# Choosing the block of a lookup by a product of block digits in PSUM and one maximum, with ScalarE and the node loads rearranged

## The diff under test

The bits of the block number of `src`, as plus or minus 2^50, and a constant row become the left operand of a further matmul, against the digits of the 49 block numbers (50 columns with one of padding). It comes first in each PSUM accumulation of a lookup: its sum is zero in the block wanted and at most -2^51 elsewhere. One maximum over PSUM then gives the value, so that the comparison, the product and the sum of VectorE go; each column takes four matmuls in place of three, on 50 columns a value in place of 49, and each batch loads six rows of digits. In `peaks` of the first convolution ScalarE scales the one-hot in place of VectorE. All stores of the first gather go to GpSimd's queue. The zeroing of `row_starts`, which rode on the gather's stores, goes to `leaders` and the first `tile_maxima`, in ScalarE's queue. In `messages` the first product of the next batch is put between the carry and the scan. The node loads of `convolved` and of the final stage run in the same block as the work on them, which waits for seven loads at a time.

```diff
-KEPT_EARLY = (TURNS * 3 // 4, TURNS * 16 // 25)
-EXP_AFTER = (TURNS * 16 // 25, TURNS * 11 // 25)
-assert TURNS - KEPT_EARLY[0] <= EXP_AFTER[1]
+KEPT_EARLY = (-1, TURNS * 16 // 25)
+EXP_AFTER = (0, TURNS * 11 // 25)
...
+        blk_rows = dram("blk_rows", [DIGITS + 1, NBE], BF16)
...
+        blk_digits = sb("blk_digits", [DIGITS + 1, 2, NBE], BF16)
...
+                    sp.wait_ge(blk_ready, DIGITS + 1)
+                    sp.dma_start(blk_rows, blk_dig[:, :, :].rearrange("a k n -> a (k n)").rearrange("a (k n) -> a k n", n=NBE)).then_inc(blk_moved, 16)
+                    sp.wait_ge(blk_moved, 16)
+                    for k in range(2):
+                        sp.dma_start(blk_digits[:, k], blk_rows).then_inc(blk_moved, 16)
...
+                    then(dve.tensor_copy(blk_i[:, 0], iota[0:1, 0:NBE]))
+                    for k in range(DIGITS):
+                        then(dve.tensor_scalar(blk_i[:, 1], blk_i[:, 0], 1 << k, None, ALU.bitwise_and))
+                        dve.tensor_scalar(blk_dig[:, k], blk_i[:, 1], 2.0 * SIGN / (1 << k), -SIGN, ALU.mult, ALU.add).then_inc(blk_ready, 1)
+                        dve.wait_ge(blk_ready, k + 1)
+                    dve.memset(blk_dig[:, DIGITS], -float(DIGITS) * SIGN).then_inc(blk_ready, 1)
...
+                    if b < RING and early < 0:
+                        pass
+                    elif b - RING <= early * RING:
                         pool.wait_ge(kept[r], 16 * (b // RING) + 16)
                     else:
                         pool.wait_ge(kept_late[r], 16 * late_count(b - RING, early))
                     for t in range(BT):
                         pool.indirect_dma_start(got[:, r, t], None, table, bass.IndirectOffsetOnAxis(
                             ap=src_i[:, b * BT + t:b * BT + t + 1], axis=0)).then_inc(gathered[r], 16)
-                    if b > early * RING + 1:
+                    if b > max(early * RING + 1, 0):
...
+                if half is not None:
+                    @block.scalar
+                    def _(act):
+                        blank = row_starts.rearrange("(p t) f -> p t f", p=P)
+
+                        def clear(b, r, turn):
+                            act.wait_ge(pairs, b * 2 + (2 * RING + 2))
+                            act.dma_start(blank[:, bass.ds(b * BT + half * HB, HB), :],
+                                          zero[:, :].rearrange("p (t f) -> p t f", f=D)).then_inc(cleared, 16)
+
+                        over_batches(act, clear)
...
-                tile_maxima(block, over, n, "l", lane_max, True)
+                tile_maxima(block, over, n, "l", lane_max, True, 0)
...
+                if fresh:
+                    @block.scalar
+                    def _(act):
+                        def scaled(b, r, turn):
+                            act.wait_ge(hot_ready, b + 1)
+                            act.activation(hot_big[:, r % 2], hot_blk[r % 2][:, :, :], ACT.Copy, scale=BIG).then_inc(big_ready, 1)
+
+                        over_batches(act, scaled)
...
-                        dve.tensor_scalar(hot_big[:, k], hot_blk[k][:, :, :], BIG, None, ALU.mult).then_inc(val_ready, 1)
+                        if not fresh:
+                            dve.tensor_scalar(hot_big[:, k], hot_blk[k][:, :, :], BIG, None, ALU.mult).then_inc(big_ready, 1)
...
-                hot_blk = sb(f"x_blk{tag}", [P, 2, BT, NBE], BF16, c)
-                picked = sb(f"picked{tag}", [P, 2, HB, count, NB], F32, c)
+                left = sb(f"x_left{tag}", [DIGITS + 1, RING, BT * P], BF16, c)
...
+                    for r in range(RING):
+                        sp.dma_start(left[DIGITS:DIGITS + 1, r], const_rows[4:5, :]).then_inc(sign_in, 16)
+
                     def load(b, r):
                         own = bass.ds(b * (BT * P), BT * P)
+                        sp.dma_start(left[0:DIGITS, r], dig_rows[7:BITS, own]).then_inc(left_in[r], 16)
...
-                        onehot_rows(dve, hot_blk[:, k], blk_pair, b, NBE, numbers).then_inc(hot_ready, 1)
 
                     def choose(b, r):
                         k = r % 2
-                        dve.wait_ge(hot_ready, b + 1)
                         for j in range(2):
                             dve.wait_ge(found_ready, b * 2 + (j + 5))
-                            dve.wait_ge(summed, b * 2 + (j + 1))
-                            dve.tensor_tensor(picked[:, j], fp[k * 2 + j][:, :, 0:wide].rearrange("p t (a n) -> p t a n", a=count),
-                                              hot_blk[:, k, j * HB:(j + 1) * HB, 0:NB].unsqueeze(2).to_broadcast([P, HB, count, NB]),
-                                              ALU.mult).then_inc(picked_ready, 1)
-                        for j in range(2):
-                            dve.wait_ge(picked_ready, b * 2 + (j + 5))
-                            dve.tensor_reduce(found[:, bass.ds(b * BT + j * HB, HB), :], picked[:, j], AX.X,
-                                              ALU.add).then_inc(summed, 1)
+                            dve.tensor_reduce(found[:, bass.ds(b * BT + j * HB, HB), :],
+                                              fp[k * 2 + j][:, :, 0:wide].rearrange("p t (a n) -> p t a n", a=count), AX.X,
+                                              ALU.max).then_inc(summed, 1)
...
+                        pe.wait_ge(left_in[r], 16 * turn)
                         for j in range(2):
-                            pe.wait_ge(picked_ready, b * 2 + (j + 1))
+                            pe.wait_ge(summed, b * 2 + (j + 1))
                             for t in range(HB):
+                                own = slice((j * HB + t) * P, (j * HB + t + 1) * P)
+                                pe.matmul(fp[k * 2 + j][:, t, 0:wide], left[:, r, own],
+                                          blk_digits[:, 0:count].rearrange("k a n -> k (a n)"), start=True, stop=False)
                                 for part in range(3):
                                     last = pe.matmul(fp[k * 2 + j][:, t, 0:wide],
                                                      hot_t[:, r, (j * HB + t) * P:(j * HB + t + 1) * P],
-                                                     value_parts[:, part], start=part == 0, stop=part == 2)
+                                                     value_parts[:, part], start=False, stop=part == 2)
...
-                tile_maxima(block, over, n + 2, tag, top)
+                tile_maxima(block, over, n + 2, tag, top, False, None if tag else 1)
...
-                    def batch(b, r, turn, since):
-                        k = r % 2
+                    def vectors(b, r, turn, since):
                         dve.wait_ge(loaded[r], 32 * turn)
                         dve.wait_ge(scanned, b + 2)
-                        w = share[:, bass.ds(b * BT - since * BT, BT)]
-                        dve.tensor_tensor(msg[:, k, 0:D + 1].rearrange("p f t -> p t f"), back[:, r, :, 0:D + 1],
-                                          bcast(w, [P, BT, D + 1]), ALU.mult).then_inc(msg_ready, 1)
-                        dve.tensor_tensor(msg[:, k, D + 1:M].rearrange("p f t -> p t f"), att[:, r],
-                                          bcast(w, [P, BT, R]), ALU.mult).then_inc(msg_ready, 1)
+                        dve.tensor_tensor(msg[:, r % 2, 0:D + 1].rearrange("p f t -> p t f"), back[:, r, :, 0:D + 1],
+                                          bcast(share[:, bass.ds(b * BT - since * BT, BT)], [P, BT, D + 1]),
+                                          ALU.mult).then_inc(msg_ready, 1)
+
+                    def attributes(b, r, since):
+                        dve.tensor_tensor(msg[:, r % 2, D + 1:M].rearrange("p f t -> p t f"), att[:, r],
+                                          bcast(share[:, bass.ds(b * BT - since * BT, BT)], [P, BT, R]),
+                                          ALU.mult).then_inc(msg_ready, 1)
+
+                    def carry(b, k):
                         dve.wait_ge(msg_ready, b * 2 + 2)
                         dve.wait_ge(scanned, b + 3)
                         dve.scalar_tensor_tensor(msg[:, k, :, 0], run[:, 1 - k, :, BT - 1], cont[:, bass.ds(b * BT, 1)],
                                                  msg[:, k, :, 0], ALU.mult, ALU.add).then_inc(carried, 1)
+
+                    def prefix(b, k):
                         dve.wait_ge(carried, b + 1)
                         dve.wait_ge(same_ready, b + 1)
                         dve.wait_ge(copied, b + 1)
...
+                                b, since = i * RING + u, low * RING + 1
+                                carry(i * RING + (u - 1), (u - 1) % 2)
+                                vectors(b, u % RING, i + (u // RING + 1), since)
+                                prefix(i * RING + (u - 1), (u - 1) % 2)
+                                attributes(b, u % RING, since)
...
-        def node_rows(tag, source, dest):
-            with phase() as c:
-                fetched = lasting(f"r_fe{tag}")
-                with nc.Block() as block:
```

(136 more changed lines are left out.)

## The computation

```python
def _kgconv(x, src, dst, e, W, b, ai_w, ai_b, aj_w, aj_b, ew_w, ew_b):
    x = x @ W.T + b
    x_i = x[dst]
    x_j = x[src]
    alpha = x_i @ ai_w.T + ai_b + (x_j @ aj_w.T + aj_b) + (e @ ew_w.T + ew_b)
    alpha = jax.nn.leaky_relu(alpha, NEG_SLOPE)
    m = jax.ops.segment_max(alpha, src, num_segments=N_NODES)
    ex = jnp.exp(alpha - m[src])
    s = jax.ops.segment_sum(ex, src, num_segments=N_NODES)
    alpha = ex / (s[src] + 1e-16)
    msg = alpha * (x_j + e)
    out = jax.ops.segment_sum(msg, dst, num_segments=N_NODES)
    return jax.nn.relu(out)
...
# after both convolutions
h_e = relu(concat([x_i, x_j - x_i]) @ W1 + b1)
edge_messages = h_e @ W2 + b2
out = segment_max(edge_messages, dst)
```

## The kernel as it stood

| what | value |
|---|---|
| time, median of 3 (lowest to highest) | 7781.74 us (7779.99 to 7786.81) |
| the profiled execution: own time, span | 7775.78 us, 7773.7 us |
| busy: PE, PEld, DVE, ACT, POOL | 3649.7, 2987.9, 5641.1, 1130.2, 5068.3 us |
| granted clock of TensorE, mean | 0.68 of full speed |
| DVE busy in the first convolution's two-value lookups, 1690 to 1820 us | 130.0 of 130 us |
| DVE busy in `messages`, 5070 to 5200 us | 123.4 of 130 us |
| highest DMA rate in a stretch of 130 us | 333 GB/s, at a share of 0.95 |
| gather of the first convolution: last indirect DMA issued | between 2640 and 2660 us |
| `messages` of the first convolution: last scans | between 3000 and 3010 us |
| idle of DVE ahead of `messages`: scan, carry, first product | 7.0, 44.1, 24.0 us in both convolutions together |
| GpSimd busy with the 49 node loads of the second `convolved` | 46.3 us |
| final stage: three operations on `f_agg`, at the end of the chain | 3.4 us each |

### Its profile

One profiled execution on the slowest core, in us unless ns is written; L12 is line 12 of the kernel. 1 busy time (PEld: TensorE's weight loads), 2 busy tenths in 40 slices (PEclk: granted clock), 3 DMA queues, 4 the chain that ended last, 5 costly groups with the idle time before them and its releaser, 6 DMA issues. The chain is left out here.

```text
span 7773.7 us, 151479 instructions
## 1 busy us (share of the span) xinstructions
PE 3649.7 (47%) x48110; PEld 2987.9 (38%) x48110; DVE 5641.1 (73%) x9242; ACT 1130.2 (15%) x1269; POOL 5068.3 (65%) x5224
## 2 busy tenths in 40 slices
PE   7967977766563000596755563000333333333331
PEld 7845656666463000465655453000222222222221
DVE  2868999999899995399999899995134444444442
ACT  0000000000003774000000003774011111111110
POOL 0057777788777402577776777776277777777775
PEclk9999976677887555558899896555555555555555
DMA  5034455788888974247765888995123333333332
GB/s 194 0 60 125 132 176 196 246 291 274 288 280 282 316 276 165 49 132 222 224 182 157 273 281 280 329 327 197 28 74 79 78 79 79 79 79 79 79 79 53
DMA packets 627958, 1324.58 MB, mean 170 GB/s; under 512 B 181951, under 2 KB 286949, under 8 KB 624667
## 3 DMA queue, kind: packets, MB, share of 16 engines
q1 hardware_dynamic: 342938, 910.93, 35.3%
q0 software_dynamic: 174048, 205.59, 13.3%
q10 hardware_dynamic: 110880, 207.04, 7.3%
HBM read 822.14 MB, written 500.89 MB: 170 GB/s over the span
## 5 line engine op out<-in xcount | busy, mean ns | idle before, releaser
L613 POOL DMA_INDIRECT got<-table,src_i x3232 | 3214.0, 994 | 1021.6 <-issue 984.8
L1621 POOL DMA_INDIRECT e_got<-b_table,e_index x1616 | 1525.3, 944 | 499.9 <-issue 400.8
L1658 DVE TENSOR_TENSOR e_pre<-e_a,e_got 128x256 f32<-128x256 f32 x404 | 172.7, 427 | 1098.0 <-DMA e_got<-b_table,e_index 1079.7
L1704 PE MATMUL e_tp<-ident,e_pre 128*128 128x128 f32 x808 | 277.4, 447 | 1143.1 <-DVE e_pre L1658 1143.1
L1075 PE MATMUL fp<-pp,x_t 128*128 128x98 bf16 x9696 | 540.0, 222 | 338.2 <-DVE x_t L1032 171.4
L1401 DVE TENSOR_TENSOR_SCAN s_run<-s_same,msg 128x1552 f32<-128x1552 bf16 x202 | 684.1, 3387 | 7.0
L1365 ACT ACTIVATE acc<-s_run 128x1552 f32<-128x1552 f32 x202 | 602.6, 2983 | 349.8 <-DVE s_run L1401 327.6
L1075 PEld LDWEIGHTS fp<-pp,x_t 128*128 128x128 bf16 x9696 | 508.5, 106 | 369.6 <-issue 193.4
L1704 PEld LDWEIGHTS e_tp<-ident,e_pre 128*128 128x128 f32 x808 | 117.0, 204 | 1217.7 <-issue 654.2
L1256 PE MATMUL segps<-ident,last 128*97 128x128 f32 x2 | 1.0, 501 | 1237.4 <-PEq L137 1237.4
L1713 PE MATMUL e_mp<-w_sb,e_hid 64*128 64x64 f32 x3232 | 452.5, 430 | 222.2 <-ACT e_hid L1730 161.7
(11 more groups left out here) (268 smaller groups left out, 7852.1 us busy)
## 6 DMA issues: line engine op xcount, KB each, us to landing
rows<-acc SPq DMA_DIRECT2D x202, 776.0 KB, 3.9
s_back<-flow SPq DMA_DIRECT2D x202, 528.0 KB
u_lo<-edge_hots SPq DMA_DIRECT2D x202, 512.0 KB
x_ti<-lane_hots SPq DMA_DIRECT2D x202, 512.0 KB
flow<-got ACTq DMA_DIRECT2D x138, 528.0 KB
got<-table,src_i POOLq DMA_INDIRECT x3232
row_starts<-zero ACTq DMA_DIRECT2D x202, 256.0 KB
edge_hots<-g_lo SPq DMA_DIRECT2D x101, 512.0 KB
```

The source lines that it names most:

```text
L613: pool.indirect_dma_start(got[:, r, t], None, table, bass.IndirectOffsetOnAxis(ap=src_i[:, b * BT + t:b * BT + t + 1], axis=0)).then_inc(g ...
L1621: pool.indirect_dma_start(got[:, u, t], None, b_table, bass.IndirectOffsetOnAxis(ap=index[:, u, t:t + 1], axis=0)).then_inc(gathered[u], 16)
```

## Expected

VectorE paces the changed stages, the gather also holds the second convolution, and DMA and TensorE limit the lookups. Gains 70 + 10 + 35 + 5 + 37 + 64 + 12 - 5 = 228 us give 7550 us, between 7455 and 7650.

## Timing with the edit

Run time went up by 19.8%.

The changed kernel takes 9322.53 us (median, 9320.52 to 9323.8) against 7781.57 us before: ratio 1.1979, 95% interval [1.1958, 1.1999]. It is 1541 us slower.

What follows compares the result with a forecast made beforehand.

Steps and rivals of the forecast that it cites:

- the term of 63 ns: Lookups: PE's 63 ns a matmul makes 64 matmuls 4.0 us a batch; 3.95 us was taken.
- The rival of the prediction: Lookups bound by TensorE at half clock, over 6 us a batch against 4.65, some 8000 us; chance of slower 0.05.
- The second convolution: Held also by its gather, messages ending just behind; VectorE's savings mostly lost, only 37 us counted.
- The rest of the change: Terms outside lookups and gather wait: scaling 35, messages 5, node loads 64, final stage 12, less 5 us.
- the gather's wait: Second convolution: GpSimd's single wait of 36.8 us, counted as 37 us gained since the exponential comes earlier.
- The node loads: Two convolutions: loads cost VectorE 219 us of waiting; overlapping saves about 32 us each, 64.
- the scaling on ScalarE: Scaling moved from VectorE: frees 101 x 0.417 = 42 us, of which 35 counted.
- The DMA limit: First convolution's lookups: DMA share already 0.88 at 288 GB/s, about 1.05 MB a batch; 3.95 us a batch taken, 70 us gained.

## Review

### Why the prediction was wrong

The forecast was 7550 us, 3% faster; the kernel took 9322.5, 20% slower.

**The main cause.** The digits product uses 7 rows of TensorE's array, the three products after it 128, and the change puts the two in turn, column by column. At each change from 7 to 128 rows or back the next weight load starts late, 0.19 us after the digits product has started, where it came 0.01 us after it with equal rows: a column of four matmuls took 0.56 us where the four alone are 0.33 us at the 1.2 GHz level, so about 0.11 us for each of 32 changes a batch. And TensorE's granted clock stayed at 0.50 through all four lookup passes, although it was busy without a break. Together a batch of two-value lookups took 8.95 us, against 4.65 us before in the first convolution and 4.01 us in the second (32.4 batches in 130 us), and one of inverse lookups 6.17 us against 2.36. Over 101 batches the four passes come to some 3050 us against some 1350 before (estimates from these batches); with the 138 us taken off that the rest of the change wins by itself, that is nearly the 1541 us lost. With the digits product filled up with rows of zeros to 128, a batch took 2.85 us in the second convolution, and the kernel 7440.2 us in place of 9322.5: the mixed rows, with the low clock that came with them, cost 1882 us.

**The step that failed.** The prediction costed the fourth matmul as one more of the same, 63 ns each, 64 of them 4.0 us a batch. That price was read from a stream in which every matmul had 128 rows; with 7 and 128 rows in turn the batch measured 8.95 us. The changes of rows were a term that the sum did not have. The diff showed the operand of 7 rows, and the profile before held the price: in `peaks` a product of 1 row and 392 columns comes ahead of products of 128 rows, with four changes a batch, and at a granted clock of 1.00 the kernel before shows

```profile
1203.63 0.33 PE L950 MATMUL gp<-mb,one 1*128 1x392 bf16 x1
1203.89 0.20 PE L953 MATMUL gp<-g_big,g_lo 128*128 128x49 bf16 x1
```

that is 0.26 us from one start to the next, where 392 columns at the 44.5 ns for 100 are 0.17 (an estimate from the run with zeros): 0.09 us for the change. With equal rows the term of 63 ns was even pessimistic: 44.5 ns a matmul at full clock, and the kernel ended at 7440.2 us, 15 us under the forecast's range.

The Trainium skill, "TensorEngine Tiling (Array Packing)", section "Key Properties", has a line that bears on it: "Mode switching requires drain: Changing tiling mode (not just tile) drains the TensorE"; the section before it lists tilings of 32 and of 64 rows, and 128 rows as no row tiling. The traces fit that: 7 against 128 rows left 0.11 us at each change, 96 against 128 rows 2.5 ns (7439.6 us, 2.93 us a batch). That a product of 7 rows puts the array into another tiling mode is not shown by any run.

**Change of rows or thin matmul.** With the eight digits products of a half batch put together ahead of the 24 others, thin as they were, the kernel took 7561.5 us; a batch took 3.27 us in the second convolution, and eight thin products followed one another as fast as those of 128 rows. So the 28 changes that went held nearly all of the loss, with the clock that came back in part.

**The rival of the prediction.** The slower case that the prediction named, lookups bound by TensorE at half clock, had the right engine and the right clock, at a chance of 0.05 and with some 8000 us. It was sized without the changes of rows. At 1.2 GHz 64 matmuls of 83 ns are 5.3 us; the 32 changes make the other 3.6 us of the 8.95. Nor would the clock alone have saved the change: 2.85 us and 32 changes at the 0.10 us measured at full clock are some 6.1 us (an estimate), still above 4.65.

**The clock.** Before, the lookups ran at a granted clock of 0.79 to 1.00 with TensorE busy 58 to 66% of the time. In the changed kernel it was 0.50 in the pause ahead of the lookups and did not rise in 900 us of unbroken work. With 128 rows throughout it was 0.50 in the same pause too (1430 to 1450 us), but 1.00 in the unbroken work from 1455 us on. What held it down was not isolated from the changes of rows: with four changes a batch it rose in the two-value lookups and stayed at 0.50 in the inverse ones.

**The second convolution.** It was forecast to be held by its gather, with 37 us to win. With the rows made equal that held: from first to last issue the gather took 2065 us, against 2120 before, and `messages` ran dry behind it (VectorE busy 47.3 of 130 us from 4940 to 5070 us). In the changed kernel it was beside the point, since the lookups were so late that the gather itself stood still for 564.8 us.

**The rest of the change.** With the old lookups put back the rest won 138 us, where the prediction counted 111 beside the 37 of the gather's wait. That wait was still there in that run (40.8 us), so the 37 us belong to faster lookups. The node loads cut VectorE's waiting in the two `convolved` stages by 219.1 - 139.6 = 80 us, where 64 were counted; the scaling on ScalarE cut a batch of `peaks` from 4.35 us (179 to 180 VectorE operations in 130 us, six a batch) to 4.04 (161, five a batch), 31 us where 35 were counted.

**The DMA limit.** The forecast capped the first lookups at 3.95 us a batch, by TensorE's 4.0 us and by a DMA share that stood at 0.88 with 288 GB/s. With equal rows they ran at 3.30 us and 372 GB/s at a share of 1.01, with TensorE busy 117.8 of 130 us and VectorE 102.2: the DMA engines were the fullest, and moved more than in any stretch of 130 us of the kernel before (333 GB/s).

### What to carry to other kernels

Before an accumulation gets one more matmul, compare the number of rows of its operands with that of its neighbours; where one is short and the stream alternates, fill it up with zeros (it cost one memset of 3.5 us a pass here) or put the short ones together. A matmul's price read from a uniform stream holds for that stream only. When work moves from VectorE to TensorE, look first at the period of the new sequence in the timeline and at the granted clock: "PE busy 130 of 130" says nothing about how much of it is waiting between matmuls.

### What the runs showed of the hardware

- A change between operands of 7 and 128 rows costs TensorE about 0.11 us at a granted clock of 0.50 and 0.09 to 0.10 us at 1.00; between 96 and 128 rows it was 2.5 ns (2.93 against 2.85 us a batch of 32 changes).
- TensorE can show as busy in every microsecond of a pass and stay at a granted clock of 0.50: 130 of 130 us in each of the six windows from 1560 to 2340 us, with matmuls of 7 and 128 rows in turn; the same matmuls on 128 rows ran at 1.00.
- Matmuls of 128 rows with a weight load each ran at 44.5 ns for 100 columns (2921 in 130 us, the loads beside them); products of 7 rows put together ran as fast.
- DMA moved 372 GB/s over 130 us, with a gather of 264-byte rows beside it.
